# Graph attention and expert network: maxima a whole block ahead, and three smaller reorderings

**Profile.** How to read it: one execution, slowest core, us unless ns; L and a number is a source line. 1 busy time by engine, 2 the same in 40 slices (tenths; PEclk the granted TensorE clock), 3 DMA queues, 4 the chain that set the end, 5 groups by cost and what they waited for, 6 DMA issues and landing times.

```text
span 2302.8 us, 22445 instructions
## 1 busy us (share of the span) xinstructions
PE 1741.7 (76%) x9179; PEld 797.5 (35%) x9179; DVE 808.3 (35%) x1407; ACT 509.1 (22%) x751; POOL 333.0 (14%) x264
## 2 busy tenths in 40 slices
PE   4995777899999997767767876767676676677776
PEld 3663444466556542222222221222222222222222
DVE  6899999884434221110101110101101121122222
ACT  1222788885421120100011110100100000010010
POOL 1012677675340000000000000000000000000000
PEclk8997888898999998888889988897888989998998
DMA  6000212211050507999999999999999999999997
GB/s 168 1 1 18 75 62 61 61 46 44 22 136 0 205 14 322 425 425 425 425 425 425 416 424 425 425 424 425 425 424 425 425 391 425 425 424 425 426 423 312
DMA packets 125087, 649.03 MB, mean 282 GB/s; under 512 B 9857, under 2 KB 12941, under 8 KB 124984
## 3 DMA queue, kind: packets, MB, share of 16 engines
q1 hardware_dynamic: 123328, 645.22, 69.1%
q10 hardware_dynamic: 1656, 2.37, 0.4%
HBM read 639.73 MB, written 3.98 MB: 280 GB/s over the span
## 4 chain that ended last, share of the span: by engine, by line
DMA 46%; PE 33%; DVE 6%; issue 2%; SPq 1%; ACT 1%; POOL 0%; DVEq 0%; ACTq 0%
DMA arena<-in_L_ffn_w_dram 46%; PE ps L1927 6%; PE ps L1683 6%; PE ps L1575 6%; PE ps L1893 5%; PE ps L1732 2%; PE ps L1639 2%; DVE ps L1094 2%; PE ps L1795 1%; DVE arena L1135 1%; SPq L541 1%; PE ps L1760 1%; DVE arena L1144 1%; PE ps L1590 1%; PE ps L1607 0%
## 5 line engine op out<-in xcount | busy, mean ns | idle before, releaser
L1893 PE MATMUL ps<-arena 128*32 128x512 f32 x2304 | 337.9, 731 | 202.3 <-DMA arena<-in_L_ffn_w_dram 195.7
L1927 PE MATMUL ps<-arena 128*32 128x384 f32 x3072 | 337.0, 590 | 167.0 <-DMA arena<-in_L_ffn_w_dram 166.7
L1575 PE MATMUL ps<-arena 125*97 125x313 f32 x640 | 220.2, 490 | 58.4 <-DVE arena L1135 55.4
L1927 PEld LDWEIGHTS ps<-arena 128*32 128x32 f32 x3072 | 104.1, 127 | 382.7 <-DMA arena<-in_L_ffn_w_dram 214.8
L600 POOL TENSOR_TENSOR arena<-arena 125x626 f32<-125x626 f32 x160 | 220.8, 1409 | 49.8 <-ACT arena L723 33.8
L1387 DVE SCALAR_TENSOR_TENSOR arena<-ps,arena 125x384 f32<-125x384 f32 x160 | 98.9, 618 | 364.4 <-PE ps L1795 362.1
L1893 PEld LDWEIGHTS ps<-arena 128*32 128x32 f32 x2304 | 76.0, 126 | 416.6 <-DMA arena<-in_L_ffn_w_dram 223.3
L1328 DVE RECIPROCAL arena<-ps 128x1 f32<-128x1 f32 x8 | 1.3, 168 | 511.3 <-PE ps L1760 511.3
L646 POOL COPY arena<-arena 128x384 f32<-128x384 f32 x14 | 7.8, 588 | 1167.4 <-PE ps L1893 856.8
L1575 PEld LDWEIGHTS ps<-arena 125*97 125x97 f32 x640 | 112.0, 186 | 147.4 <-DVE arena L1135 55.1
L732 ACT ACTIVATE ps<-arena 125x626 f32<-125x626 f32 x160 | 124.8, 780 | 58.0 <-DVE arena L1135 38.8
(11 more groups left out here) (251 smaller groups left out, 1620.4 us busy)
## 6 DMA issues: line engine op xcount, KB each, us to landing
arena<-in_L_ffn_w_dram SPq DMA_DIRECT2D x382, 1536.0 KB, 15.7
arena<-al_dram SPq DMA_DIRECT2D x16, 313.0 KB, 4.0
arena<-row_dram SPq DMA_DIRECT2D x16, 312.5 KB, 3.7
arena<-row_dram SPq DMA_DIRECT2D x16, 273.4 KB, 4.4
arena<-in_x_dram SPq DMA_DIRECT2D x1, 3360.0 KB
out_dram<-arena SPq DMA_DIRECT2D x5, 672.0 KB
arena<-in_L_ffn_phi_dram SPq DMA_DIRECT2D x1, 3072.0 KB, 27.8
arena<-in_L_ffn_w_dram SPq DMA_DIRECT2D x4, 768.0 KB, 21.5
```

The source lines that it names most:

```text
L1575: last = m.matmul(OUTB[:, f, :], H1[:, k, b % HEADS, :], PR[u % 3][:, HS2 * f:HS2 * f + HS2], start=(k == 0), stop=(k == NT - 1))
L1893: last = m.matmul(ps[32 * q:32 * q + 32, j, :], XGS[:, k, q, PSLOT * b:PSLOT * b + 32], w[q][:, 512 * j:512 * j + 512], start=(u == 0), st ...
L1927: last = m.matmul(ps[32 * q:32 * q + 32, 3 + f, 0:HALF], HTS[:, 2 * k + j, q, PSLOT * b:PSLOT * b + 32], w[q][:, D * j + HALF * f:D * j + ...
```

**Timings so far.**

| what | value |
|---|---|
| median of three runs | 2310.6 us |
| profiled execution, its time | 2304.85 us |
| profiled execution, its span | 2302.8 us |
| busy: TensorE, VectorE, ScalarE, GpSimd | 1741.7, 808.3, 509.1, 333.0 us |
| chain that ended last: DMA of the expert weights | 46% of the span |
| DMA rate in the weight stream, most slices of 57.6 us | 424 to 426 GB/s |
| DMA rate in the slice from 1842 to 1900 us | 391 GB/s |

**Computes.**

```python
# gat_layer, first with 8 heads of 96, then with 1 head of 768
h = (x @ W).reshape(n, heads, out_c)
al_s = jnp.einsum('nhc,hc->nh', h, a_src)
al_d = jnp.einsum('nhc,hc->nh', h, a_dst)
e = jax.nn.leaky_relu(al_s[src] + al_d[dst], NEG_SLOPE)
m = jax.ops.segment_max(e, dst, num_segments=n)
ex = jnp.exp(e - m[dst])
z = jax.ops.segment_sum(ex, dst, num_segments=n)
out = jax.ops.segment_sum(h[src] * (ex / (z[dst] + 1e-16))[:, :, None], dst, num_segments=n)
...
# soft mixture: 64 experts with 16 slots each
logits = jnp.einsum('bmd,npd->bmnp', x, phi_n)
D = jax.nn.softmax(logits, axis=1)
C = jax.nn.softmax(logits.reshape(bsz, m, n * p), axis=-1)
Xs = jnp.einsum('bmd,bmnp->bnpd', x, D)
hdn = jnp.einsum('bnpd,ndh->bnph', layernorm(Xs), w1) + b1[:, None, :]
Ys = jnp.einsum('bnph,nhd->bnpd', gelu(hdn), w2) + b2[:, None, :]
Y = jnp.einsum('bsd,bms->bmd', Ys.reshape(bsz, n * p, d), C)
```

**Modification.** The running maxima of a block are all made two blocks ahead, within one block (before, half of them were made within the block before that). TensorE transposes them behind the eighth unit (before, the fifth), the shift's columns come behind the tenth unit (before, the seventh), and the row behind the next block's first. The last two blocks keep the old places. GpSimd's scaling of a finished block's output moves from the third unit to the seventh. ScalarE's second root of the layer norm moves behind the first two tiles' copies. The combine's first transposes and parts begin one use later. The last two output tiles are stored one by one.

```diff
...
 NPART = 2 * NT
 PARTS = {}
 _n = 0
-for _q in range(10 * 2 * KD + 2, 16 * 2 * KD):
+for _q in range(10 * 2 * KD + 3, 16 * 2 * KD):
     _m = min(_n + (2 if _q < 14 * 2 * KD else 3), _n - _n % NPART + NPART, (ST - 1) * NPART)
     PARTS[divmod(_q, 2 * KD)] = (_n, _m)
     _n = _m
...
     _r = HC * (_b % HEADS)
     REGROUPED[_b % 2].append(REGROUPED[_b % 2][-1] + 1 + (_r // 128 != (_r + HC - 1) // 128))
 NPB = 3
+FULL = NBLK - 2
 NEAR = 3
 SOON = 7
 EARLY_IN = {HEADS + 2: 0, HEADS + 3: 1, HEADS + 4: 2, HEADS + 5: 3}
...
 
         def turn_at(p, u):
 
-            if (p, u) == (10, 1):
+            if (p, u) == (10, 2):
                 return 0
             a, b = parts_at(p, u)
             return b // NPART if b > a and b % NPART == 0 else None
...
                     g = n // (2 * USES)
                     sp.dma_start(B2G, fb2[g * GE:g * GE + GE, :]).then_inc(b2g_in, 16)
 
-            for i in range(0, NT, 2):
-                sp.wait_ge(part_added, 2 * NT * (ST - 1) + 2 * i + 4)
+            stores = [(0, 2), (2, 4), (4, 6), (6, 8), (8, 9), (9, 10)]
+            for i, j in stores:
+                sp.wait_ge(part_added, 2 * NT * (ST - 1) + 2 * j)
                 for a, b in ROWS:
-                    sp.dma_start(out.rearrange("(t p) d -> p t d", p=NP)[a:b, i:i + 2, :], X2[a:b, i:i + 2, 0:D]).then_inc(out_done, 16)
-            sp.wait_ge(out_done, 16 * NT)
+                    sp.dma_start(out.rearrange("(t p) d -> p t d", p=NP)[a:b, i:j, :], X2[a:b, i:j, 0:D]).then_inc(out_done, 16)
+            sp.wait_ge(out_done, 32 * len(stores))
+
 
 
         @block.gpsimd
...
             for b in range(NBLK):
                 for k in range(NT):
                     add(NT * b + k)
-                    if k == 2 and b >= 2:
+                    if k == HT + 1 and b >= 2:
                         scaled(b - 2)
             scaled(NBLK - 2)
             scaled(NBLK - 1)
...
                 a.copy(PH[s // FG][:, :, 128 * (s % FG):128 * (s % FG) + 128], PSW(2 * (s % 2), KD)).then_inc(phT_stored, 1)
             act.wait_ge(nrm_ready, 1)
             a.activation(NRM, NRM, ACT.Sqrt).then_inc(nrs_ready, 1)
-            for n, t in enumerate((slice(0, SOON), slice(SOON, NT))):
+            def deviations(n):
+
+                t = slice(SOON * n, SOON if n == 0 else NT)
                 act.wait_ge(var2_ready, n + 1)
                 a.activation(STD[:, t], STD[:, t], ACT.Sqrt).then_inc(std2_ready, 1)
+
+            deviations(0)
 
             def x_by_feature(i):
                 act.wait_ge(xcT_psum, i + 1)
...
 
             x_by_feature(0)
             x_by_feature(1)
+            deviations(1)
             for i in range(NT):
                 logits(i)
                 if i + 2 < NT:
...
                     running_max(b, k)
                 columns(b)
                 row_out(b)
-            for k in range(HT):
-                running_max(2, k)
             for b in range(NBLK):
                 for k in range(NT):
                     weighted(NT * b + k)
-                    if k < HT and b + 2 < NBLK:
-                        running_max(b + 2, k + HT)
-                    if k == HT + 1:
+                    if k == 0 and 1 <= b <= FULL:
+                        row_out(b + 1)
+                    if b < FULL:
+                        if k < 2:
+                            running_max(b + 2, 2 * k)
+                            running_max(b + 2, 2 * k + 1)
+                        elif k + 2 < NT:
+                            running_max(b + 2, k + 2)
+                    if k == NT - 1 and b >= 2:
+                        elu(b - 2)
+                    if k == (NT - 1 if b < FULL else HT + 1):
                         columns(b + 2)
-                    if k == HT + 2:
+                    if k == HT + 2 and b >= FULL:
                         row_out(b + 2)
-                        if b + 3 < NBLK:
-                            running_max(b + 3, 0)
-                    if k >= HT + 3 and b + 3 < NBLK:
-                        running_max(b + 3, k - HT - 2)
-                    if k == NT - 2 and b >= 2:
-                        elu(b - 2)
-                if b + 3 < NBLK:
-                    running_max(b + 3, HT - 2)
-                    running_max(b + 3, HT - 1)
 
             columns(NBLK + 2)
             row_out(NBLK + 2)
...
                     gather(NT * b + k)
                     if b in EARLY_IN and 0 <= k - 3 < KD:
                         project_early(EARLY_IN[b], k - 3)
-                    if k == HT - 1:
+                    if k == (NT - 3 if b < FULL else HT - 1):
                         if b + 2 < NBLK:
                             turn_max(b + 2)
                         if b >= 1:
                             turn_z(b - 1)
-                    if k == HT + 1:
+                    if k == (NT - 1 if b < FULL else HT + 1):
                         turn_rows(b + 2)
                     if b >= NBLK - 2 and k in (1, 4, 7):
                         i = 3 * (b - NBLK + 2) + k // 3
```

**Forecast.** The prediction took VectorE's work plus waits to bound early attention blocks, and TensorE what follows the flips up to the weight stream. Gains of 9 + 2.4 + 3.7 + 0.7 = 16 us gave 2295 us, range 2284 to 2305.

**Outcome.** Change in run time: -0.7%.

The changed kernel takes 2293.86 us (median of 4 runs, 2290.0 to 2296.37) against 2311.26 us before (median of 4, 2306.64 to 2314.21). The ratio is 0.993 with a 95% interval of 0.9911 to 0.9949: 17 us less. Single runs of one kernel spread by 6 to 13 us. The two profiled executions have spans of 2302.8 and 2294.3 us, 8.5 us apart, because that of before was a short one of its kind and that of after a long one; so the profiles are read stretch by stretch, and the kernels are compared by their medians.

What follows compares the result with a forecast made beforehand.

Steps and rivals of the forecast that it cites:

- The attention blocks: First attention layer, ten early blocks: net 0.4 to 1.3 us gained in each, about 9 us.
- VectorE's wait for the transposed maxima: Early attention blocks: wait of 1.09 + 0.26 us for TensorE goes, with two units put between request and shift.
- new bubble behind ScalarE: Early attention blocks: three heavy units together and no maximum in unit 8 bring an estimated 0.5 us back.
- the blocks with projections: First attention layer, blocks 21.0 us long with TensorE at 18.31 us: no gain taken.
- The forecast's other side: Attention: late row starves TensorE; 1.5 us more in fourteen blocks, 2325 us; chance of slower by over 0.3%: 0.05.
- The roots: Second flip's 3.56 us wait for ScalarE's copy behind the last variance's root: about 2.4 us go.
- The combine: Border of stage 5: transposes and ScalarE's copies hold back the hidden units' copy; 3.7 of 4.6 us come back.
- The last stores: Kernel's tail: the last store halves, 0.7 us gained by estimate.

**Why the time fell as forecast, and why not where it was forecast.**

Forecast were 2295 us with 16 us gained; measured were 2293.86 us and 17 us. The cause of the outcome is three separate gains that add up, each looked at in a kernel with that part alone: the attention's reordering 9.0 us (2300.84 us against 2309.79), the roots 3.9 us (2305.86), the combine's later begin 3.2 us (2306.58), together 16.1 us. Of the three times that of the roots alone isn't clear of noise; its gain is read in the traces, 5.4 us at the place of the change. All of them lie ahead of the weight stream's first use or in a gap of the stream, and what lies there is passed on to the end.

**The attention blocks: the size came out, the step failed.** The forecast took 9 us from ten early blocks, by taking away VectorE's wait for the transposed maxima (1.35 us in the one block read) against a new bubble behind ScalarE estimated at 0.5 us, and nothing from blocks 10 to 13, in which TensorE also makes projections for the second layer. The seven blocks 3 to 9 took 139.0 us before and 138.5 us after, and 138.3 to 139.1 us in all five traces that have the old or the new order with nothing else in this layer changed. So this step gave nothing there, and that the sum came out near the measured time is in part luck. The account of the blocks, in us over the seven:

| | before | after |
|---|---|---|
| VectorE waits for TensorE | 6.0 | 0 |
| elu's length above its 0.86 us | 3.1 | 0 |
| VectorE waits for ScalarE at the tenth unit | 0 | 7.7 |
| the clamp's length above its 0.17 us | 4.0 | 5.3 |
| sum | 13.1 | 13.0 |

Elu is VectorE's last step on a finished block's output. The clamp is the maximum with zero times a factor, one of the small steps (125x5 elements) by which VectorE makes the shift. Three sizes were off. The wait to be removed was 6.0 / 7 = 0.86 us a block and not 1.35: one block had been taken for all, and 0.26 us of that one the trace puts down to VectorE's own reciprocal. The new bubble was 7.7 / 7 = 1.1 us and not 0.5. The kernel with GpSimd's scaling one unit later splits it: 0.8 us is ScalarE's pair of activations, made just before the tenth unit's exponential, and the remaining 0.3 us is the row that GpSimd waits for. And the times that elu and the clamp lose beside GpSimd were left out altogether, before and after. Of the losses that are left, the clamp's is the one whose removal is shown: with the clamp's input in PSUM, nothing else changed, the seven blocks fell from 138.5 to 132.5 us and the kernel from 2293.86 to 2287.08 us.

The reason given for the removed wait was wrong too. The forecast said that the transposes had been asked for one unit before the shift reads them, and that the change puts two between. In both orders it is two: asked for behind the fifth unit and read behind the seventh, then behind the eighth and the tenth. In the kernel before, VectorE had only two multiplications to do between the last maximum and the shift:

```profile
402.53 0.85 DVE L1097 SCALAR_TENSOR_TENSOR arena<-arena,ps 125x626 f32<-125x626 bf16 x1
403.31 1.52 DVE L1135 SCALAR_TENSOR_TENSOR arena<-ps,arena 125x626 f32<-125x626 f32 x2
```

L1097 is the last maximum. In the changed kernel elu, which the diff moves ahead of the shift, and the wait for ScalarE stand there as well: VectorE comes to the shift 3.0 to 3.8 us after the last maximum, and TensorE's transposes are done 1.75 us after it (before, 1.8 to 3.0 us; all in blocks 3 to 9). So it is not an earlier request that took the wait off. Without the wait of 0.8 us behind ScalarE there would be 2.2 us in between, by estimate from these times, which is still enough.

Nor are the blocks as even as the forecast had them (fourteen of 19.5 to 22.4 us each): there are sixteen, eleven of them, 2 to 12, in that range, and the first two and last three take 16.5 to 19.3 us.

The 6.5 us that the first layer did gain in the profile are 3.0 us at its start, 1.6 in blocks 0 to 2, 0.5 in blocks 3 to 9 and 4.5 in blocks 10 to 12, less 3.1 in the last three. The 3.0 and the 3.1 belong together: five maxima (4.4 us, from 235.65 to 240.07 us) left the front and stand in block 13, which so far had only five. The 4.5 us lie in the blocks with projections, where nothing was expected. There VectorE had waited 7.5 us in four blocks for the transposes, up to 2.7 us at once; in the changed kernel it waited 0.2 us, and the three heavy units around the border did not starve TensorE (its waits for VectorE's multiplications in blocks 10 to 12: 7.2 us, 1.4 at the longest, against 8.1 and 2.1 before). How much these blocks gain varies. With the attention part alone, the same code in this layer, they took 63.0 us instead of 59.9 and VectorE waited 1.6 us for the transposes in one of them. TensorE's granted clock over the three blocks was 0.92 there, 1.00 in the changed kernel and 0.89 before (64.4 us); whether the clock set the length or followed it, no run shows. Over all traces without another edit in this layer, the last multiplication starts at 552.7, 553.7 and 554.8 us in the old order and at 545.9 and 546.2 us in the new one, 7.7 us earlier by the means.

**The forecast's other side was real but small.** The forecast's strongest rival was that the shift's row, coming three units later, would hold up GpSimd and ScalarE in mid-block and starve TensorE beside the projections, for 2325 us. The row's round trip through DRAM did get onto the chain of waits, GpSimd waiting 1.3 us a block for it. With GpSimd's scaling moved one unit on, that wait was gone in the first fourteen blocks; it gave 2 us in the seven early blocks and 4.6 us in the last three (55.7 to 51.1), and the kernel took 2289.01 us. The row's delay cost a part of the gain, not all of it.

**The roots: mechanism right, size half.** ScalarE's second root stood ahead of its copy of the second flipped tile, and TensorE waited for that copy. The forecast counted this wait only, 2.4 us. The wait fell by 2.5 us, from 3.56 to 1.03. But first flip to second product fell from 13.73 to 8.29 us, by 5.4 us, because with the longer wait TensorE's granted clock fell to 0.50 and the next flip and the first product ran slower (1.48 and 7.61 us, instead of 0.83 and 5.32 us). The kernel with the roots alone shows the same 8.29 us.

**The combine: right in place and size.** 3.7 us were forecast at the border between the two halves of stage 5, by beginning the combine's transposes one use later, so that they don't hold back the copy of the hidden units. In the profile from the last use before the border to the last use of the next half it is 89.1 us instead of 92.7, 3.6 us less, and 4.0 us or more with this part alone, whose median is 3.2 us lower.

**The last stores: nothing.** 0.7 us were forecast for storing the last two output tiles one by one, an estimate that no row or run shows; from the last additions' start to the end it takes 17.5 us before and after. The queue issues twelve transfers in 11.86 us instead of ten in 11.12; that this uses up what the smaller last store may save is not shown. The stores alone were not run. In the eight traces this stretch is 17.5, 17.8, 18.0 and 18.0 us with the new stores, and 17.5, 17.5, 17.5 and 17.7 us with the old ones.

**What stays open.** By medians the clamp in PSUM gives 7 us, in the profile the first layer ends 13.2 us earlier. Executions of one kernel differ by 6 us and more, and the profiled one of that kernel was 5.6 us faster than its median, that of the changed kernel 2.5 us slower; which part varies with the run wasn't settled. The attention's parts (the maxima and the shift, elu one unit later, GpSimd's scaling four units later) were not run apart, so what each gives is not known.

**What to carry to other kernels.**

When a wait is taken off a nearly full engine, read the whole block for what that engine will wait for next, and average the wait over all blocks before it enters a sum: here 1.3 us a block went (0.86 of waits, 0.44 of elu's length) and came back whole from two other sources (1.1 behind ScalarE, 0.2 in the clamp). Count in the code how many units lie between a request and its use, in the old order and in the new, before a wait is put down to that distance. Look for tiny instructions with large times; here a 125x5 instruction of 1.46 us beside neighbours of 0.16 us was a wait in disguise. Closing a wait of TensorE can be worth twice its length where the clock falls behind it, as here 5.4 us for 2.5.

**What the runs showed of the hardware.**

VectorE's clamp, a tensor_scalar of 125x5 elements with its operand and its result in SBUF, took up to 1.47 us in the changed kernel, and where it was long it ended within 0.03 us of the end of GpSimd's running addition; the same instruction with its operand in PSUM took 0.17 us beside the same additions. Elu, 97x626 with two inputs in SBUF, took 1.06 to 1.58 us in blocks 2 to 9 before, ending 0.67 us behind the end of a GpSimd addition each time, and 0.86 us after the change; where it kept 0.86 us, a GpSimd addition beside it took 1.9 to 2.2 us, against 1.3 to 1.5 us for the others. The Trainium skill, "SBUF — State Buffer", section "Who interferes with whom", says that VectorE's second pair of ports is GpSimd's only one and an exclusive lock: of two instructions that both need it, whoever issues first has it for its whole length and the other "fully blocks". This case's traces agree (1.46 against 0.17 us for the clamp, and for elu one engine or the other delayed).

TensorE's granted clock around the flips of the logits' tiles: up to the wait of 3.56 us the engine had been busy without a gap (16.00 of 16.00 us from 753 us, clock 1.00). Behind the wait the clock was 0.50, that is 1.2 GHz, and by 785 us it was 1.00 again, 2.4 GHz. With the wait cut to 1.03 us it stayed at 1.00. The windows, of the kernel before and then of the changed one (us; busy us by TensorE, its weight loads, VectorE, ScalarE and GpSimd; TensorE clock, DMA share, GB/s):

```profile
777.00:779.00 2.00, 0.88 (x5) 0.91 (x6) 0.94 (x4) 0.94 (x3) 1.25 (x4) 0.54 1.03 427
779.00:781.00 2.00, 2.00 (x5) 1.06 (x4) 0.68 (x1) 0.85 (x2) 0.00 (x0) 0.50 0.99 415
770.00:790.00 20.00, 16.44 (x49) 8.77 (x48) 4.46 (x11) 3.22 (x8) 1.33 (x4) 0.83 0.75 301
```

```profile
770.00:790.00 20.00, 18.97 (x70) 9.93 (x68) 5.58 (x12) 5.24 (x12) 0.92 (x4) 1.00 0.97 394
```

The Trainium skill, "TensorE: Matmul & The Clock Gate", section "What's actually happening", says that the gate has just these two levels and sets them by how busy the array has been lately. This case's traces agree: 0.50 behind the long wait, 1.00 behind the short one.
